# A two-layer decoder: a third buffer for the second half of queries and keys in the first attention over the context

## The diff under test

The second half of queries and keys gets a third buffer. It lies in two regions that the shared expert uses after the attention: the keys in `act2`, the queries in `up2`. The second half of item b now goes to buffer b mod 3, the first half stays at b mod 2, and there is one semaphore for each buffer. The load of the second half of item b + 2 moves from the end of step b to its beginning: it waits only for the probabilities of item b - 1, and stands ahead of the source block in the order of the sync engine. Two small memsets and a fifth copy of the head rows set up the new buffer. The load of the first routed expert's two up weights, which go into a buffer of the keys, now waits for the probabilities of the last item instead of those of the one before it.

```diff
-        half_in = [pair(f"half_in{h}_") for h in range(2)]
+        half_in = [[sem(f"half_in{h}_{r}") for r in range(2 + h)] for h in range(2)]
...
+        third_k = prog.act2.rearrange("p u t -> p (u t)").bitcast(BF16)[:, 0:K_WIDE]
+        third_q = prog.up2[:].rearrange("p u t -> p (u t)").bitcast(BF16)[:, 0:Q_WIDE]
+
+        def ring_of(b, h):
+
+            return b % (2 + h)
+
+        def queries_of(b, h):
+            return third_q if ring_of(b, h) == 2 else q_sb[ring_of(b, h)][:, h]
+
+        def keys_of(b, h):
+            return third_k if ring_of(b, h) == 2 else k_sb[ring_of(b, h)][:, h]
...
                 def load_half(b, h):
-                    s = b % 2
-                    sp.dma_start(by_head(q_sb[s], h, T)[0:SHIFT_ROW],
+                    landed = half_in[h][ring_of(b, h)]
+                    sp.dma_start(by_head(queries_of(b, h), T)[0:SHIFT_ROW],
                                  prog.q_stack[0][h, :, :, b:b + 1].rearrange("g (d h) b t -> (g d) h (b t)", h=HH)
-                                 ).then_inc(half_in[h][s], 16)
+                                 ).then_inc(landed, 16)
...
                 for b in range(B):
                     if b + 2 < B:
+                        if b > 0:
+                            sp.wait_ge(pe_prob, NPU * b)
+                        load_half(b + 2, 1)
                         sp.wait_ge(pe_val, NKT * (b + 1))
                         load_src(b + 2)
                         sp.wait_ge(g_base, b + 1)
...
                         load_half(b + 2, 0)
                     if b > 0:
                         store_rows(b - 1)
-                    if b + 2 < B:
-                        sp.wait_ge(pe_prob, NPU * (b + 1))
-                        load_half(b + 2, 1)
...
-                sp.wait_ge(pe_prob, NPU * (B - 1))
+                sp.wait_ge(pe_prob, NPU * B)
                 load_up(0)
...
-                        pe.wait_ge(half_in[h2][s], (16 + 16 * len(K_PARTS)) * (b // 2 + 1))
+                        pe.wait_ge(half_in[h2][ring_of(b, h2)], (16 + 16 * len(K_PARTS)) * (b // (2 + h2) + 1))
...
-                pe.wait_ge(heads_set, 4)
+                pe.wait_ge(heads_set, 5)
...
-                for s in range(2):
-                    for h in range(2):
-                        nc.scalar.copy(by_head(k_sb[s], h, S2)[SHIFT_ROW:P],
+                for r in range(3):
+                    for h in range(r // 2, 2):
+                        nc.scalar.copy(by_head(keys_of(r, h), S2)[SHIFT_ROW:P],
...
+                    if s == 1:
+                        nc.vector.memset(third_q[0:SHIFT_ROW, HH * T:], 0.0)
+                        nc.vector.memset(third_k[:, HH * S2:], 0.0)
```

More of the change, by code:

```diff
@@ L2396, in stage_cross_experts, with by_head @@
         LOGIT_COLS, POS_COLS = 256, 384
-        def by_head(tile, h, n):
-            return tile[:, h, 0:HH * n].rearrange("p (h n) -> p h n", h=HH)
+        def by_head(half, n):
+            return half[:, 0:HH * n].rearrange("p (h n) -> p h n", h=HH)
         def earlier(engine, semaphore, n, per=1):
@@ L2411, in load_half @@
                 def load_half(b, h):
-                    s = b % 2
-                    sp.dma_start(by_head(q_sb[s], h, T)[0:SHIFT_ROW],
+                    landed = half_in[h][ring_of(b, h)]
+                    sp.dma_start(by_head(queries_of(b, h), T)[0:SHIFT_ROW],
                                  prog.q_stack[0][h, :, :, b:b + 1].rearrange("g (d h) b t -> (g d) h (b t)", h=HH)
-                                 ).then_inc(half_in[h][s], 16)
+                                 ).then_inc(landed, 16)
                     for at, end in K_PARTS:
-                        sp.dma_start(by_head(k_sb[s], h, S2)[at * DH:end * DH],
+                        sp.dma_start(by_head(keys_of(b, h), S2)[at * DH:end * DH],
                                      prog.k_stack[0][b, 0:end - at, :, h].rearrange("k (d h) n -> (k d) h n", h=HH)
-                                     ).then_inc(half_in[h][s], 16)
+                                     ).then_inc(landed, 16)
                 def load_src(b):
@@ L2491, in score_unit @@
                 def score_unit(b, u):
-                    s, h2 = b % 2, u * 2 // NU
+                    h2 = u * 2 // NU
                     if u % (NU // 2) == 0:
-                        pe.wait_ge(half_in[h2][s], (16 + 16 * len(K_PARTS)) * (b // 2 + 1))
+                        pe.wait_ge(half_in[h2][ring_of(b, h2)], (16 + 16 * len(K_PARTS)) * (b // (2 + h2) + 1))
                     if u >= 2:
@@ L2502, in score_unit @@
                         ins = nc.tensor.matmul(ps_score[:, (u % 2) * 2 + j, 0:S2],
-                                               q_sb[s][0:SHIFT_ROW, h2, at_q:at_q + P],
-                                               k_sb[s][0:SHIFT_ROW, h2, at_k:at_k + S2], start=True, stop=True)
+                                               queries_of(b, h2)[0:SHIFT_ROW, at_q:at_q + P],
+                                               keys_of(b, h2)[0:SHIFT_ROW, at_k:at_k + S2], start=True, stop=True)
                     ins.then_inc(pe_score, 1)
@@ L2526, in prob_unit @@
                 def prob_unit(b, k):
-                    s, q4, t = b % 2, k // NKT, k % NKT
+                    q4, t = k // NKT, k % NKT
                     at, done = KEYS[t][0], b * NPU + k
@@ L2536, in prob_unit @@
                         ins = nc.tensor.matmul(ps_prob[k % 2][:, j * T:(j + 1) * T],
-                                               k_sb[s][:, h // HH, at_k:at_k + P],
-                                               q_sb[s][:, h // HH, at_q:at_q + T], start=True, stop=True)
+                                               keys_of(b, h // HH)[:, at_k:at_k + P],
+                                               queries_of(b, h // HH)[:, at_q:at_q + T], start=True, stop=True)
                     ins.then_inc(pe_prob, 1)
@@ L2788, in shift_rows @@
                     act.wait_ge(pe_shift[h], b + 1)
-                    nc.scalar.copy(by_head(q_sb[b % 2], h, T)[SHIFT_ROW:P],
+                    nc.scalar.copy(by_head(queries_of(b, h), T)[SHIFT_ROW:P],
                                    ps_misc[:].bitcast(BF16)[SHIFT_ROW:P, 0:T].unsqueeze(1).broadcast_to([32, HH, T])
```

## What the kernel has to compute

```python
def _L0_xattn_ref(query, key, value, Wq, bq, Wk, bk, Wv, bv, Wo, bo):
    ...
    q = _split_heads(query @ Wq.T + bq, B)
    k = _split_heads(key @ Wk.T + bk, B)
    v = _split_heads(value @ Wv.T + bv, B)
    scores = jnp.einsum('bhqd,bhkd->bhqk', q, k) * inv_sqrt_d
    weights = jax.nn.softmax(scores, axis=-1)
    out = jnp.einsum('bhqk,bhkd->bhqd', weights, v)
    ...
def _L0_ffn_ref(x, group_centroids, expert_centroids, bias, wg, wu, wd, sg, su, sd):
    ...
    shared = jax.nn.silu(xf @ sg) * (xf @ su) @ sd
    ...
x = x + _L0_xattn_ref(_layernorm(x, axis=-1), ctx_1024, ctx_1024, ...)
x = x + _L0_ffn_ref(_layernorm(x, axis=-1), ...)
```

## Where the time went without the edit

| | before |
|---|---|
| median of 3 runs (lowest to highest) | 1815.88 us (1813.91 to 1823.87) |
| the profiled execution's own time | 1813.3 us |
| its span in the trace | 1811.6 us |
| mean granted TensorE clock | 0.924 |
| TensorE busy (matmul) | 1499.1 us, 83% |
| VectorE, ScalarE, GpSimd busy | 807.0, 682.3, 459.3 us |
| steps 1, 2 and 3, from the matmuls of one item's values to those of the next | 19.0, 15.8, 15.3 us |
| one half's load: queries, and keys in three transfers | 150.0 + 270.8 + 180.5 + 90.2 = 691.5 KB |

### One profiled run, no edit

The page is one execution under the profiler, slowest core; times in us unless marked ns, Lnnn a source line. Parts: engine busy times, 40 slices in busy tenths (PEclk is TensorE's granted clock), DMA queues, the critical chain, the costliest instruction groups (busy, mean ns, idle before and its releaser), DMA issues. The chain is left out here.

```text
span 1811.6 us, 30753 instructions
## 1 busy us (share of the span) xinstructions
PE 1499.1 (83%) x11670; PEld 1128.5 (62%) x11670; DVE 807.0 (45%) x2290; ACT 682.3 (38%) x1411; POOL 459.3 (25%) x437
## 2 busy tenths in 40 slices
PE   3989994488887799999999945988689999909992
PEld 2556652266665566888888843655456676609991
DVE  4655554456776542221222114676466666511111
ACT  1543351356555421222222221555655555503330
POOL 0212110001133354565666520011111111040003
PEclk9999996599999899999999976899889999959996
DMA  6432332687766221677777745344577676229992
GB/s 242 131 123 79 115 115 73 142 148 129 122 107 118 38 84 47 183 199 203 198 189 200 199 103 114 87 103 110 113 131 123 114 116 110 46 86 356 343 342 85
DMA packets 256670, 256.57 MB, mean 142 GB/s; under 512 B 117572, under 2 KB 230108, under 8 KB 251036
## 3 DMA queue, kind: packets, MB, share of 16 engines
q1 hardware_dynamic: 212508, 223.68, 48.4%
q0 software_dynamic: 41152, 28.50, 8.4%
q10 hardware_dynamic: 2880, 2.62, 0.4%
HBM read 197.31 MB, written 57.20 MB: 140 GB/s over the span
## 5 line engine op out<-in xcount | busy, mean ns | idle before, releaser
L2735 PE MATMUL cross_ps_score<-cross_q,cross_k 128*128 128x250 f32 x1024 | 223.5, 376 | 0.8 <-DVE cross_q L3150 0.8
L2735 PEld LDWEIGHTS cross_ps_score<-cross_q,cross_k 128*128 128x128 f32 x1024 | 195.6, 191 | 23.9 <-DVE cross_q L3150 1.0
L3159 DVE TENSOR_TENSOR cross_prob<-cross_act_,cross_ps_score 128x250 f32<-128x250 f32 x128 | 53.2, 416 | 268.4 <-ACT cross_act_ L2855 268.4
L3238 POOL DMA_INDIRECT x_sum<-cross_ye,cross_token x64 | 128.6, 2009 | 80.8 <-ACT cross_ye L2861 68.7
L1754 ACT ACTIVATE layer_parts<-layer_ps_prob 128x400 f32<-128x400 f32 (+1 forms) x192 | 96.9, 507 | 102.9 <-PE layer_ps_prob L1577 100.8
L2882 DVE TENSOR_REDUCE cross_nmax<-cross_ps_score 100x2 f32<-100x722 f32 x128 | 111.8, 903 | 46.1 <-PE cross_ps_score L2502 45.8
L2765 ACT ACTIVATE cross_prob<-cross_ps_prob 128x400 f32<-128x400 f32 (+1 forms) x192 | 94.7, 505 | 73.5 <-PE cross_ps_prob L2536 68.2
L2747 PE MATMUL cross_ps_prob<-cross_val,cross_prob 128*125 128x256 f32 x512 | 115.8, 379 | 0.0
L2855 ACT ACTIVATE cross_act_<-cross_ps_score 128x250 f32<-128x250 f32 x128 | 48.5, 379 | 167.8 <-PE cross_ps_score L2735 166.5
L2747 PEld LDWEIGHTS cross_ps_prob<-cross_val,cross_prob 128*125 128x125 f32 x512 | 93.5, 188 | 12.8
L3228 POOL DMA_INDIRECT cross_xe<-ln_rows,cross_token x64 | 79.7, 1245 | 82.1 <-PE cross_ps_misc L2721 57.6
(11 more groups left out here) (398 smaller groups left out, 2952.2 us busy)
## 6 DMA issues: line engine op xcount, KB each, us to landing
experts_w<-in_w SPq DMA_DIRECT2D x40, 1024.0 KB, 6.7
k_stack<-mixer_part SPq DMA_DIRECT2D x32, 541.5 KB, 3.6
cross_k<-in_wg SPq DMA_DIRECT2D x32, 512.0 KB
cross_k<-in_wu SPq DMA_DIRECT2D x32, 512.0 KB
cross_val<-in_wd SPq DMA_DIRECT2D x32, 512.0 KB
cross_k<-k_stack SPq DMA_DIRECT2D x32, 270.8 KB
layer_stacks<-k_stack SPq DMA_DIRECT2D x32, 270.8 KB, 5.1
mixer_ctx<-in_ctx_t POOLq DMA_DIRECT2D x16, 361.0 KB, 4.4
```

Of the source, the lines that this page charges most:

```text
L2735: ins = nc.tensor.matmul(ps_pre[m][:, side, 0:CAP], w[s][:, k, m * P:(m + 1) * P], xt[s][:, k, :], start=(k == 0), stop=(k == KD - 1))
L3238: g.indirect_dma_start(prog.x_sum, bass.IndirectOffsetOnAxis(token[:, 2 * e + t:2 * e + t + 1], 0), ye[s][:, t, :], None, compute_op=ALU.a ...
```

## A guess before measuring

TensorE's order of work was taken to set a step of some 15.3 us when nothing holds it up. 1815.9 us less 2.3 us of stalls plus 3.5 us at the start gave 1817 us, range 1811 to 1822 us.

## Timing with the edit

The kernel needs nearly the same time, 0.27% more.

| | before | after |
|---|---|---|
| median, timed side by side | 1817.31 us | 1821.53 us |
| ratio of after to before, 95% interval | | 1.0027 [1.0016, 1.0037] |
| profiled execution's own time, span | 1813.3, 1811.6 us | 1822.67, 1821.0 us |
| mean granted TensorE clock | 0.924 | 0.922 |

The change makes the kernel slower, by 0.27% or 4.9 us (2.9 to 6.7 us by the interval). The two spans, of one execution each, differ by more, 9.4 us, but 2.34 us of that is there before the stage begins (its first load is issued at 344.19 us before and at 346.53 us after), where no instruction was changed. So the traces are compared by lengths of steps, not by times from the start.

A forecast was written before the change was run, and what follows sets the result against it.

The forecast's parts named there:

- a cost of 3.5 us: Stall at 380.69 us before step 1's first unit, 2.71 us in the kernel before: grows by about 3.5 us.
- a gain of 2.3 us: Fifth score unit, over the whole loop: stalls of 0.72, 0.57 and 1.04 us go, together 2.33 us.
- no change that counts: Whole kernel: 1817 us expected, with chances 0.05 faster, 0.90 same, 0.05 slower.
- the stated range: Whole kernel's time: 1811 to 1822 us, around the expected 1817 us.
- they should all go: Three stalls before the fifth score unit, 2.33 us together: removed by a whole step more for the load.
- The cost of the load ahead: Clogged DMA queue at the start: item 2's second half takes 3.0 to 4.6 us at 155 to 235 GB/s.
- ScalarE's fifth copy: Copy of the head rows at the stage's start: 2.5 us, fits in ScalarE's 5.60 us of idle time.
- The stall of step 1: Before step 1's first unit, 2.71 us: waits for a first half, which keeps its two buffers; it stays.
- The feared further slow steps: After step 1: 4.6 us stall draws one or two more steps to 19.0 us, 1826 us; slower has chance 0.05.
- The later wait before the first expert's weights: Load of the first expert's weights: waiting for the last step before it should cost nothing.

## Afterwards

### Why the prediction was wrong

**The main cause.** The kernel is 4.9 us slower, for the most part because the second half of the queries and keys of batch item 2, 0.708 MB, now goes into a crowded DMA queue ahead of that item's first half, which is wanted earlier. TensorE waits 7.78 us for that first half instead of 2.71 us, and step 1 (a step is the work on one of the 16 batch items) takes 23.68 us instead of 19.03 us. The same 0.708 MB added to the kernel before, with nothing reading it, made the whole kernel slower by a ratio of 1.0025 [1.0010, 1.0041], against 1.0027 [1.0016, 1.0037] for the change. With that one load put back behind the first half, step 1 was 19.67 us and the ratio 1.0008 [0.9992, 1.0024].

**The outcome was called too even.** The prediction set a cost of 3.5 us, for the longer stall at the start, against a gain of 2.3 us, for three stalls that would go, expected 1817 us and spoke of no change that counts. Both terms named what does happen, and both were sized wrong, in the same direction: the traces give 4.65 us for step 1 and 0.86 us of gain in steps 2 to 6, a sum of +3.8 us instead of +1.2 us. That is inside the measured 2.9 to 6.7 us. The 1.1 us up to the measured 4.9 us are not explained; they are smaller than what steps 7 to 14 vary by from trace to trace (142.90 to 148.66 us in six kernels). The measured 1821.53 us is inside the stated range, but the side by side comparison shows a slowdown where none that counts was forecast.

**The step that failed most: "they should all go" was read as "they all come back".** The prediction added up three stalls in front of the fifth score unit, 0.72, 0.57 and 1.04 us, and booked their sum (the fifth is the first that reads a second half). They did all go, but only 0.86 of the 2.33 us came back. In the step with the longest of them nothing did: 16.39 us before, 16.38 us after. The two fences below show the second half of that step, step 6. Before, TensorE waits for the transfer:

```profile
466.68 0.48 PE L2502 MATMUL cross_ps_score<-cross_k,cross_q 96*128 96x361 bf16 x2 [1.04 <-DMA cross_k<-k_stack]
...
469.96 0.22 PE L2522 MATMUL cross_ps_misc<-consts_sb,cross_split 100*32 100x100 bf16 x1
```

After, it starts that unit 9.74 us into the step instead of 10.56 us, and waits for VectorE a few microseconds later, before it transposes the next item's row maxima:

```profile
472.24 0.47 PE L2515 MATMUL cross_ps_score<-cross_k,cross_q 96*128 96x361 bf16 x2 [0.23 <-DVE cross_nmax L2895]
...
476.29 0.22 PE L2535 MATMUL cross_ps_misc<-consts_sb,cross_split 100*32 100x100 bf16 x1 [0.71 <-DVE packed_sb L2920]
```

VectorE has a chain of routing operations in this step beside the maxima, and it set the pace behind the stall already before. Its own timeline before shows it: the operation that releases this transposition, the sum into the residual (the last line), runs at the end of an unbroken row of VectorE work.

```profile
466.45 0.90 DVE L2882 TENSOR_REDUCE cross_nmax<-cross_ps_score 100x2 f32<-100x722 f32 x1
...
467.68 0.90 DVE L2882 TENSOR_REDUCE cross_nmax<-cross_ps_score 100x2 f32<-100x722 f32 x1
468.50 1.03 DVE L2999 TENSOR_REDUCE cross_any_hot<-cross_hot 100x128 bf16<-100x512 f32 x1
469.45 0.41 DVE L2907 TENSOR_TENSOR packed_sb<-cross_ps_misc,cross_base 100x256 f32<-100x256 f32 x1
```

The same operation after:

```profile
475.83 0.40 DVE L2920 TENSOR_TENSOR packed_sb<-cross_ps_misc,cross_base 100x256 f32<-100x256 f32 x1
```

Step 6 starts at 456.12 us before and at 462.50 us after, so this sum starts 13.33 us into the step in both kernels, with the stall and without it.

**The cost of the load ahead came out at the upper end of its bounds.** The prediction took 3.0 to 4.6 us for 0.708 MB at the 155 to 235 GB/s of the stretch, and used 3.5 us. The load alone, added to the kernel before, lengthened the stall by 3.99 us, which is 177 GB/s; taken out of the changed kernel, it shortened the stall by 4.37 us. The whole stall grew by 5.07 us and the step by 4.65 us; why the step grew less is open. With the queries alone put ahead the cost was 0.94 us for 150.0 KB, about their share by bytes (0.95 us). The Trainium skill, "DMA: Bandwidth & Descriptors", section "Bandwidth", lists a transfer of 1 MB issued from GpSimd with 6.15 us and with 341 GB/s; for 0.708 MB the time gives some 4.2 us and the rate some 2.1 us, both estimates from that page. The 3.99 us measured here lie near the first and not near the second, for a load in pieces of 200 and 722 bytes, in a stretch that moved 151 to 204 GB/s.

**What was left out.** The third buffer seems to have a cost of its own in the start. With the buffer alone, all loads in their old places, the stall was 3.42 us instead of 2.71 us, and with the one load put back it was 3.41 us. The prediction looked only at whether ScalarE's fifth copy fits in its idle time. It does (2.59 us, with 3.49 us of idle time left). A wait for an earlier load, at 356 to 359 us, points the same way: it is 1.18 to 1.54 us in the four traces with the buffer and 0.93 and 1.03 us in the two without. How the buffer would do it no run here isolates. The whole time with the buffer alone was level: ratio 1.0004 [0.9990, 1.0019].

**What was right.** The stall of step 1 waits for the first half, which kept its two buffers, and it grew; the early loads in the steady steps did no harm (62.11 us for steps 2 to 5 with them and without the load at the start, 62.96 us in the kernel before). The feared further slow steps, for 1826 us, did not come: TensorE's granted clock was 0.50 and 0.69 in the two 5 us windows from 385 us on in the changed kernel and 0.54 and 0.78 in the two from 380 us on in the kernel before, then 1.00 in both, and the next three steps took 15.27 us each. The later wait before the first expert's weights cost nothing visible: their load is issued 21.08 us after the start of the last item's values in the kernel before and 19.75 us after it in the changed kernel.

### What to carry to other kernels

An earlier load made one step 4.65 us longer here, with a load behind it that was wanted sooner. It is only free if nothing that is wanted sooner stands behind it in the queue: at the start of a stage, where the buffers are being filled, price it by its bytes at the rate of that stretch and look for the transfer that TensorE waits for next. Fill a deeper ring behind the loads of the first steps. Even so the third buffer bought nothing that was measured: with that one load put back the ratio was 1.0008 [0.9992, 1.0024], for step 1 was still 0.64 us longer than before and steps 2 to 5 only 0.85 us shorter. And a stall that is taken away pays back only down to the next engine's limit: read the other engines' work up to the next wait in the same step before booking it.

### What the runs showed of the hardware

- In the crowded start the issue itself can take long: one transfer's issue takes 4.14 us at 367.12 us, against 0.59 us for one at 375.78 us. The time goes to whatever stands next in the order (4.18 us for the source block in the kernel before, 4.14 us for the queries in the changed one), so the long issue names the place of the clog and not the transfer to blame. The first half behind it is what arrived late.
- Pieces of 200 bytes cost about the same per byte as the mix of 200 and 722 bytes: 0.94 us for 150.0 KB against 4.37 us for 691.5 KB. Each is a difference between two traces, and a cost by number of transfers would fit almost as well.
